# The expert stage of a fused attention and expert-layer kernel: fewer padded rows, rows loaded already transposed, the last routing moved beside the first tiles

### Which function is being tuned?

```python
# x (4, 512, 256), ctx_768 (4, 512, 192); E = 8 experts, M = 1024, K = 2
def attn(q_in, c, Wq, bq, Wk, bk, Wv, bv):
    query, key, value = q_in @ Wq + bq, c @ Wk + bk, c @ Wv + bv
    return softmax(query @ key.T / sqrt(256)) @ value          # per batch, one head

def ffn(x, Wr, W1, b1, W2, b2):
    probs = softmax(einsum('bsh,eh->bse', x, Wr))
    top_v, top_i = top_k(probs, 2)
    top_v = top_v / top_v.sum(-1, keepdims=True)
    out = zeros_like(x)
    for e in range(8):
        w_e = where(top_i == e, top_v, 0.0).sum(-1)
        h = gelu(einsum('bsh,mh->bsm', x, W1[e]) + b1[e])      # exact gelu
        y = einsum('bsm,hm->bsh', h, W2[e]) + b2[e]
        out = out + y * w_e[..., None]
    return out

x = x + attn(layernorm(x), ctx_768, ...)
x = x + ffn(layernorm(x), ...)
```

### What was edited?

A tile may now be either 256 rows of one expert or two blocks of 128 rows of different experts. Five tiles of 256 rows are made from the first three batches alone ("early"); from what is left and the fourth batch come eleven more tiles of 256 rows and seven single blocks of 128, which fill three tiles of two experts and a last tile of one block. So there are 16 + 3 + 1 = 20 tiles with 16*256 + 7*128 = 4,992 rows, where there were 23*256 = 5,888. The rows are split once, by GpSimd before they are written, into float16 high and low parts of the same size in bytes; a tile's rows are read by a transposing DMA straight into `xT`, and a second DMA fetches the four values beside each row. The transposes on TensorE and the split by VectorE are gone from each tile. The layer norm, logits, ranks and places of the fourth batch are worked out during tiles 0 to 2, its rows are written after the output of tile 1, and a second table for the late tiles follows after tile 2. The gate's exponentials move from ScalarE to a power on GpSimd. The loops over tiles are written out. The padding of a region points at spare output rows, and rows that a tile has again get a gate of 0.

The core of the diff (blank lines dropped, `...` where lines are left out):

```diff
-TILES = (2 * N + E * (TR - 1)) // TR
...
+EARLY = -(-(2 * (B - 1) * LQ - E * (TR - 1)) // TR)
+BLOCKS = (2 * N - EARLY * TR + E * (P - 1)) // P
+SINGLES = E - 1
+PAIRS = (BLOCKS - SINGLES) // 2
+LATE = PAIRS + SINGLES
+SLOTS = EARLY + LATE
+SEG = 2 * E
+XB = 2
+MB = 4
+def expert_tiles():
+    pairs = [(s,) for s in range(EARLY + PAIRS)]
+    singles = list(range(EARLY + PAIRS, SLOTS))
+    return pairs + [tuple(singles[k:k + 2]) for k in range(0, SINGLES, 2)]
...
+TILES = expert_tiles()
+NTILES = len(TILES)
+def is_pair(t):
+    return TILES[t][0] < EARLY + PAIRS
+def halves(t):
+    return 2 if is_pair(t) else len(TILES[t])
+BEFORE = [sum(halves(k) for k in range(t)) for t in range(NTILES + 1)]
...
+        xT = sm("xT", [P, XB, 2 * DC, TR], F16)
...
+            def load_rows(t):
+                if t >= XB:
+                    sp.wait_ge(h_full, QUARTERS * (t - XB + 1))
+                if t >= MB:
+                    sp.wait_ge(added, 16 * BEFORE[t - MB + 1])
+                wide = TR if is_pair(t) else P
+                for r, slot in enumerate(TILES[t]):
+                    first = sp.value_load(row_of[0:1, slot:slot + 1], min_val=0, max_val=E * REGION - wide)
+                    sp.dma_start_transpose(xT[:, t % XB, :, r * P:r * P + wide],
+                                           rows[bass.ds(first, wide), 0:D].bitcast(F16)).then_inc(xt_in[t % XB], 16)
+                    sp.dma_start(xm[:, t % MB, r:r + wide // P, :],
+                                 rows[bass.ds(first, wide), D:ROW].rearrange("(h p) d -> p h d", p=P)).then_inc(meta_in[t % MB], 16)
             sp.wait_ge(tables_ready, 1)
+            sp.wait_ge(pads_set, 16 * E)
+            sp.wait_ge(sent[0], 16 * QT * 4)
+            sp.wait_ge(sent[1], 16 * QT * 2)
+            load_rows(0)
+            load_rows(1)
+            sp.wait_ge(low_ready, UNITS)
+            sp.dma_start(b2_sb[:], b2.partition_broadcast(P)).then_inc(b2_in, 16)
+            for t in range(2, EARLY):
+                load_rows(t)
+            sp.wait_ge(tables_ready, 2)
             for i in range(2):
-                sp.wait_ge(sent[i], 16 * NT)
+                sp.wait_ge(sent[i], 16 * QT * 4)
+            for t in range(EARLY, NTILES):
+                load_rows(t)
+            sp.wait_ge(spare_set, 16)
...
+                high, low = (send[b % 2][:, :, k * (D // 2):(k + 1) * (D // 2)].bitcast(F16) for k in range(2))
+                nc.gpsimd.tensor_copy(high, xn2[:]).then_inc(row_split, 1)
+                pool.wait_ge(row_split, 2 * b + 1)
+                nc.gpsimd.tensor_tensor(low, xn2[:], high, ALU.subtract).then_inc(row_split, 1)
...
+                nc.gpsimd.tensor_tensor(ratio[:], euler[:], gap[:], ALU.pow).then_inc(ratio_ready, 1)
...
+            second_over_first(B - 2)
+            send_rows(B - 2, 0)
+            send_rows(B - 2, 1)
             rsqrt(1, B - 1, ln2_var, ln2_rstd)
-            for b in range(B - 2, B):
-                send_rows(b, 0)
-                send_rows(b, 1)
+            split_rows(B - 1)
+            def scatter(t):
+                for r in range(halves(t)):
+                    pool.wait_ge(y_ready, BEFORE[t] + r + 1)
+                    if r == 0 or not is_pair(t):
+                        pool.wait_ge(added, 16 * (BEFORE[t] + r))
+                    pool.indirect_dma_start(out=out, out_offset=bass.IndirectOffsetOnAxis(
+                                                ap=xm[:, t % MB, r, META - 1:META].bitcast(I32), axis=0),
+                                            in_=y2[:, t % 2, r, :], in_offset=None, compute_op=ALU.add).then_inc(added, 16)
+            pool.wait_ge(stored, 16 * (B - 1))
+            pool.wait_ge(spare_set, 16)
+            scatter(0)
+            second_over_first(B - 1)
+            scatter(1)
+            send_rows(B - 1, 0)
+            send_rows(B - 1, 1)
+            for t in range(2, EARLY):
+                scatter(t)
             pool.wait_ge(stored, 16 * B)
-            pool.wait_ge(spare_set, 16)
-            def scatter(t, u):
-                if not isinstance(t, int) or t:
-                    pool.wait_ge(added, t * 32)
-                for r in range(2):
-                    pool.wait_ge(y_ready, t * 2 + (r + 1))
-                    pool.sem_inc(half_done, 1)
-                    pool.indirect_dma_start(out=out, out_offset=bass.IndirectOffsetOnAxis(ap=idx[:, u, r:r + 1], axis=0),
-                                            in_=y2[:, u, r, :], in_offset=None, compute_op=ALU.add).then_inc(added, 16)
-            scatter(0, 0)
-            with pool.Fori(1, TILES - 1, 2) as t:
-                for k in range(2):
-                    scatter(t + k, (k + 1) % 2)
+            for t in range(EARLY, NTILES):
+                scatter(t)
...
-            turn_normal(B - 1)
             add_all(UNITS - 2)
...
-            def turn_tile(t, slot):
-                wait_rows(pe, t, slot)
-                for c in range(DC):
-                    for r in range(2):
-                        i = nc.tensor.transpose(xT_ps[:, c * TR + r * P:c * TR + (r + 1) * P],
-                                                xt[:, slot, r, c * P:(c + 1) * P], ident[:])
-                i.then_inc(turned, 1)
-            def hidden(t, e):
-                pe.wait_ge(xs_ready, t + 1)
+            def hidden(t, experts):
+                pe.wait_ge(xt_in[t % XB], rows_in(t))
+                wide = TR if is_pair(t) else P
                 for m in range(MC):
-                    k = 0
-                    for w, r in ((w1h, xh), (w1h, xl), (w1l, xh)):
-                        for c in range(DC):
-                            at = c * M + m * P
-                            i = nc.tensor.matmul(h_ps[m // MQ][:, (m % MQ) * TR:(m % MQ + 1) * TR],
-                                                 w[:, bass.ds(e, 1), at:at + P].rearrange("p a n -> p (a n)"),
-                                                 r[:, c, :], start=(k == 0), stop=(k == 3 * DC - 1))
-                            k += 1
+                    for r, e in enumerate(experts):
+                        k = 0
+                        for w, x_at in ((w1h, 0), (w1h, DC), (w1l, 0)):
+                            for c in range(DC):
+                                at = c * M + m * P
+                                to = (m % MQ) * TR + r * P
+                                i = nc.tensor.matmul(h_ps[m // MQ][:, to:to + wide],
+                                                     w[:, bass.ds(e, 1), at:at + P].rearrange("p a n -> p (a n)"),
+                                                     xT[:, t % XB, x_at + c, r * P:r * P + wide],
+                                                     start=(k == 0), stop=(k == 3 * DC - 1))
+                                k += 1
                     if m % MQ == MQ - 1:
                         i.then_inc(h_full, 1)
...
+            pe.wait_ge(tables_ready, 1)
+            now = experts_of(0)
             pe.wait_ge(low_ready, UNITS)
-            tile(0, 1)
-            tile(1, 0)
-            with pe.Fori(2, TILES - 2, 2) as t:
-                for k in range(2):
-                    tile(t + k, (k + 1) % 2)
-            tile(TILES - 1, None)
+            for t in range(NTILES):
+                hidden(t, now)
+                if t == 0:
+                    turn_normal(B - 1)
+                    logits(B - 1)
+                if t == 1:
+                    ranks(B - 1)
+                if t == EARLY - 1:
+                    pe.wait_ge(tables_ready, 2)
+                then = experts_of(t + 1) if t + 1 < NTILES else None
+                second(t, now)
+                now = then
...
+            for t in range(NTILES):
+                if t == EARLY:
+                    act.wait_ge(tables_ready, 2)
                 gelus(t)
-                act.wait_ge(warmed, (t + 3) // 2)
-                gelus(t + 1)
+                if t == 0:
+                    turned_rows("x2t", B - 1)
+                    take_logits(B - 1)
...
+                link(nc.vector.scalar_tensor_tensor(out=others[:], in0=first_one[:], scalar=LEAST,
+                                                    in1=less_top[:], op0=ALU.mult, op1=ALU.add))
+                nc.vector.tensor_reduce(gap[:], others[:], AX.X, ALU.max).then_inc(gap_ready, 1)
+                dve.wait_ge(gap_ready, b + 1)
...
+            def early_table():
...
+                nc.vector.tensor_tensor(row_of[:, 0:EARLY], early_at[:], slot_row[:], ALU.add).then_inc(tables_ready, 1)
...
+            def late_table():
+                end = nextrow[:, B, :]
...
+                nc.vector.tensor_copy(row_of[:, EARLY:SLOTS], late_start[:]).then_inc(tables_ready, 1)
...
             aggregate(1, B - 1, stats2_ready, ln2_var)
+            early_table()
             scale(UNITS - 3)
-            ln2_apply(B - 1)
             low(UNITS - 4)
             scale(UNITS - 2)
-            route_logits(B - 1)
-            route_first(B - 1)
-            route_second(B - 1)
```

(97 more changed lines are left out.)

373 lines of the change are left out of this document (197 added, 176 removed).

### What did one profiled run look like?

One profiled execution on the slowest core, in us unless ns is written; L12 is line 12 of the kernel. 1 busy time (PEld: TensorE's weight loads), 2 busy tenths in 40 slices (PEclk: granted clock), 3 DMA queues, 4 the chain that ended last, 5 costly groups with the idle time before them and its releaser, 6 DMA issues.

```text
span 478.9 us, 9857 instructions
## 1 busy us (share of the span) xinstructions
PE 411.0 (86%) x2876; PEld 317.9 (66%) x2877; DVE 319.3 (67%) x895; ACT 198.8 (42%) x339; POOL 142.2 (30%) x133
## 2 busy tenths in 40 slices
PE   3989899779898654039999999999999999999991
PEld 1345547436465543028888888888888888888880
DVE  2104755876769575917777777777777777777771
ACT  0214956775667464203443343333333434343330
POOL 8200300304253446800333222222223333222222
PEclk9999999999989975559999999999999999999997
DMA  7930037227534715240233332222222233332211
GB/s 241 327 117 0 22 117 247 90 88 237 203 121 130 258 65 167 78 144 1 46 50 67 53 53 44 46 44 44 44 44 44 44 49 62 56 54 44 44 22 23
DMA packets 32482, 43.46 MB, mean 91 GB/s; under 512 B 3088, under 2 KB 27920, under 8 KB 32336
## 3 DMA queue, kind: packets, MB, share of 16 engines
q1 hardware_dynamic: 19840, 27.24, 19.5%
q0 software_dynamic: 8880, 12.69, 13.8%
q10 hardware_dynamic: 3744, 3.31, 2.0%
HBM read 28.45 MB, written 14.78 MB: 90 GB/s over the span
## 4 chain that ended last, share of the span: by engine, by line
PE 73%; DVE 11%; ACT 4%; issue 4%; DMA 4%; POOL 2%; SPq 1%; POOLq 1%; DVEq 0%; ACTq 0%
PE o_ps L653 25%; PE s_ps L633 12%; PE t_ps L633 12%; PE proj L473 5%; PE s_ps L507 4%; PE o_ps L526 4%; PE proj L621 3%; PE proj L465 3%; DVE w2l L953 2%; PE proj L494 2%; POOL rows L404 2%; DMA xt<-rows 2%; PE proj L481 2%; PE t_ps L517 1%; DMA w2l<-ctxT 1%
## 5 line engine op out<-in xcount | busy, mean ns | idle before, releaser
L436 POOL DMA_INDIRECT out<-y,idx x46 | 72.5, 1576 | 196.7 <-DVE y L1189 189.7
L826 ACT ACTIVATE g<-s_ps,b_sb,down 128x256 f32<-128x256 f32 x92 | 46.9, 560 | 157.1 <-PE s_ps L633 157.1
L653 PE MATMUL o_ps<-w2h,gl 128*128 x368 | 100.3, 273 | 0.0
L653 PE MATMUL o_ps<-w2h,gh 128*128 x368 | 100.3, 273 | 0.0
L653 PE MATMUL o_ps<-w2l,gh 128*128 x368 | 100.3, 273 | 0.0
L1157 DVE TENSOR_SCALAR gh<-g,up 128x512 f16<-128x512 f32 x92 | 44.8, 486 | 40.9 <-ACT g L826 40.1
L1159 DVE SCALAR_TENSOR_TENSOR gl<-g,up,gh 128x512 f16<-128x512 f32 x92 | 69.1, 751 | 3.3
L826 ACT ACTIVATE g<-t_ps,b_sb,down 128x256 f32<-128x256 f32 x92 | 46.9, 559 | 13.5 <-PE t_ps L633 13.5
L404 POOL DMA_INDIRECT rows<-send,place x32 | 39.1, 1222 | 34.2 <-DVE place L1010 25.6
L653 PEld LDWEIGHTS o_ps<-w2l,gh 128*128 128x128 f16 x368 | 36.0, 98 | 4.2
L653 PEld LDWEIGHTS o_ps<-w2h,gl 128*128 128x128 f16 x368 | 36.0, 98 | 4.2
(11 more groups left out here) (160 smaller groups left out, 681.8 us busy)
## 6 DMA issues: line engine op xcount, KB each, us to landing
staged<-W1T SPq DMA_DIRECT2D x8, 1024.0 KB
staged<-W2T SPq DMA_DIRECT2D x8, 1024.0 KB
xt<-rows SPq DMA_DIRECT2D x23, 260.0 KB, 2.7
rows<-send POOLq DMA_DIRECT2D x8, 260.0 KB, 8.2
out<-x_sb ACTq DMA_DIRECT2D x4, 512.0 KB
w2l<-ctxT SPq DMA_DIRECT2D x4, 256.0 KB
x_sb<-x SPq DMA_DIRECT2D x2, 512.0 KB, 10.6
x_sb<-x ACTq DMA_DIRECT2D x2, 512.0 KB, 5.3
```

Of the source, the lines that this page charges most:

```text
L436: pool.indirect_dma_start(out=out, out_offset=bass.IndirectOffsetOnAxis(ap=idx[:, u, r:r + 1], axis=0), in_=y2[:, u, r, :], in_offset=None ...
L653: i = nc.tensor.matmul(y_ps[r][:, 0:D], l[:, m, r * P:(r + 1) * P], w[:, bass.ds(e, 1), m * D:(m + 1) * D].rearrange("p a n -> p (a n)"), ...
L826: i = nc.scalar.activation(g[:, m, :], h_ps[s][:, (m % MQ) * TR:(m % MQ + 1) * TR], ACT.Gelu, bias=b1_sb[:, bass.ds(e, 1), m:m + 1].rearra ...
```

### What were the times without the change?

| | |
|---|---|
| median of 3 runs | 478.15 us (478.12 to 479.55) |
| span of the profiled execution | 478.9 us |
| TensorE, matmul | 411.0 us busy, 86% |
| TensorE, weight load | 317.9 us busy, 66% |
| VectorE | 319.3 us busy, 67% |
| ScalarE | 198.8 us busy, 42% |
| GpSimd | 142.2 us busy, 30% |
| second-layer matmuls, line 653 | 24.8% of the chain of waits |

### What happened to the run time?

Faster: a run takes 6.2% less time than it did.

The changed kernel takes 449.07 us (median of 4 runs, 446.18 to 452.12), against 478.41 us of the kernel before beside it: a ratio of 0.9377, 95% interval 0.9328 to 0.9426. Executions of one and the same kernel differ here by several us (446.18 to 452.12 for this one), so where two medians lie within a few us of each other, the rows of the traces decide what a variant did.

The account below looks back on a forecast made before the run. TensorE was taken to bound the expert stage: first matmul at 195, plus 210.5 of tile work, 2.7 and 14 given back, 13 of tail and 3 of allowance, gave 438 us, with a range of 424 to 462.

Parts of the forecast that it names:

- the tail: After the last matmul: 11.3 us before; scatters of single blocks in series may add 2, so 13 us.
- the allowance: Added to the whole sum: 3 us for written-out code and a few more waits.
- the earlier start: Start of the expert stage: weights near 192, early rows near 189, first matmul near 195 instead of 211.82.
- given back: Tiles 0 to 2: 2.7 us for the first tile's slow half, 4 us of added TensorE work, about 10 of waits.
- the tile work: Expert stage on TensorE: 23 tiles taking 256 us before; large tiles, mixed tiles and last block sum to 210.5 us after.
- 16 tiles of 256 rows: Large tiles of the expert stage: 10.5 us each without the transposes, 168 us.
- three mixed tiles and the block: End of the expert stage: mixed tiles 11.5 us each, 34.5 together; last single block, gelu and split uncovered, 8 us.
- The rival forecast: Expert stage: a tile's transposing DMA takes say 13 us, 20 loads pace the stage, 481 us; slower overall had 0.07.

### Why was the prediction right, and where its terms were off?

The forecast was 438 us with a range of 424 to 462; 449.07 was measured. The direction and the size held, the likeliest value was 11 us low. Four of the six terms came out longer than forecast, by 13.9 us together, the tail and the allowance shorter by 4.2, so little of the nearness is luck. The sum itself let the 16.8 us of the earlier start and the 16.7 us given back cancel, which left the tile work as the gain, and that is how it came.

**The main cause of the gain is the number of padded rows.** With the late part made of tiles of 256 rows only, 23 tiles in all and everything else as changed, the kernel took 478.31 us, against 449.07 with the blocks of 128 rows; it was 0.9894 of the kernel before (0.9836 to 0.9951). In the trace three mixed tiles and one block, 45.9 us, stand in place of seven tiles of 10.64 us (74.5 us), which makes 28.6 us, nearly the whole gain of 29.3 us. The earlier start, the missing transposes and the split by GpSimd give some 5 us (1.1%) together by that ratio; the two sums overlap by 4 us, less than the runs of one kernel differ.

The terms of the sum against the profiled execution, in us:

| term | expected | measured |
|---|---|---|
| first matmul of the stage at | 195 | 197.15 |
| 16 tiles of 256 rows | 16 x 10.5 = 168 | 16 x 10.64 = 170.2 |
| three mixed tiles and the block | 42.5 | 390.18 to 436.1, 45.9 |
| given back in tiles 0 to 3 | 2.7 + 14 = 16.7 | 65.3 - 4 x 10.64 = 22.8 |
| from the last matmul to the end | 13 | 11.8 |
| allowance | 3 | 0 |
| sum | 438 | 447.9 |

**Given back: the term most out of size, 6.1 us.** Waits and added work were well sized: 4.8 us in tile 0, 3.7 in tile 1, 4.8 in tile 3, 13.3 against the 14 expected. What the forecast lacked is that each of these stretches was followed by a second layer at a granted clock of 0.64, 0.63 and 0.71: 2.6, 2.7 and 2.1 us more than the 5.38 us at full clock. With the first layer of tile 0, 2.0 us, that is 9.4 us where 2.7 were forecast for the start alone. That the clock follows the waits, and is not left over from the start, is shown for tiles 1 and 3: with GpSimd's power ahead of the first output, tile 1 lost its wait and its second layer fell from 8.13 to 5.26 us at a clock of 1.00, while tile 3, its wait unchanged, took 8.31 us. With the second table in VectorE's gaps tile 3 lost its wait and its second layer ran at 1.00, and the kernel took 443.02 us. How much is lost varies: in another execution of the unchanged kernel the layers of tiles 1 and 3 lost 1.1 and 1.3 us, not 2.7 and 2.1.

**Start: nearly right, but dearly bought.** The forecast expected the weights near 192 and the transposing load somewhat above 2.65 us. The weights came at 197, because the staging transfer of the last one ended only at 188.8 us and its square, scale, high and low part follow one another; the load (3.3 us in the median, issued at 190.5) was done before. What the overlap itself is worth was measured by undoing it: with all routing, writes and the late table ahead of the stage the first matmul came at 220.46, 23.3 us later, and the kernel took 454.75 us against 450.19. The overlap gives 23.3 us and takes back some 19. That start at 220.46 is 8.6 us later than the kernel before's 211.82, with the last rows sent 11.7 us later than there (213.41, not 201.75), so a part of what the overlap hides came with the change. Another 2 us went in the attention stage: GpSimd's split holds up VectorE (1.22 us instead of 0.18 for one operation in each of two batches); without the low part the last residual came 2.2 us earlier.

**Large tiles: 0.14 us of the 0.52 came back as a wait.** The second layer takes 5.38 us instead of 5.24. In the timeline the gap, 0.15 us beyond the usual spacing, stands ahead of its 13th matmul, which needs the third split; before, the transposes stood between the layers and covered it. That cause is read from the trace and was not tested by a run.

**Mixed tiles: 13.4 to 13.8 us, not 11.5.** The forecast looked to weight loads; the first 48 matmuls of 128 columns take 57 ns each with their loads, so these did not show. In the next 48 they take 84 ns, and 1.3 us pass before the second layer. The limit is that the weights' addresses are worked out from registers: with fixed addresses a mixed tile took 12.06 us, while reading the expert numbers earlier only moved the pause into the first layer (13.13 and 13.78 us, kernel 450.32 us). The rest above 11 us is the way through the gelu and the split.

**The rival forecast, that the transposing load sets the pace,** did not come to pass: 3.3 us from issue to landing against 10.6 us a tile. The tail after the last matmul was 11.8 us against 11.3 before, so the outputs of single blocks, one behind the other, cost little; putting the mixed tiles ahead of the large late ones changed the time by less than its spread (447.06 us).

### What carries over to other kernels?

Count the padding first: rows that the tile shape adds cost the full rate of the bottleneck engine, and taking 896 rows of padding out of 5,888 rows was worth more here (28.6 us) than the whole overlap of the routing (some 5 us). At 10.64 us for 256 rows the 896 rows would be 37 us, by estimate; the difference went into mixed tiles that take 13.4 to 13.8 us. Work moved beside a saturated TensorE must go where the helping engine waits for TensorE anyway; put behind the results of a tile it opens a hole, and the hole costs 1 to 3 us more at the lower clock. Putting the same moved work in such gaps and into the wait for the last weights, with GpSimd's split out of VectorE's way and the mixed tiles ahead of the large late ones, took another 14.6 us off (435.60 us), for the same operations.

### What did the runs show of the hardware?

Waits of 3.4 to 4.8 us of TensorE were followed by second layers of 6.5 to 8.3 us at a mean granted clock of 0.63 to 0.80, that is partly at 1.2 instead of 2.4 GHz, although TensorE was busy throughout. In tile 0 the same came (7.9 and 8.0 us at 0.64, in two executions) behind 4.8 us in which TensorE was idle only 1.4 us and otherwise ran eight transposes and 16 matmuls of 8 columns; the waits of 1.3 us in the mixed tiles, between wide matmuls, left the clock at 1.00.

The clock can also fall in the attention stage. The windows from 60 to 80 us of the changed kernel and of the variant with the expert numbers read earlier, whose instructions there are the same:

```profile
60.00:80.00 20.00, 18.64 (x79) 11.10 (x78) 11.00 (x25) 13.01 (x19) 6.11 (x3) 1.00 0.54 177
```

```profile
60.00:80.00 20.00, 18.85 (x54) 9.44 (x54) 12.29 (x30) 9.47 (x13) 4.17 (x3) 0.76 0.38 122
```

In the second everything after it is 5 us later, up to the first matmul of the stage (202.48 against 197.15). The trace of the variant with 23 tiles has 0.76 in this window too, and its first matmul at 203.92. What makes the clock fall there in one execution and not in the other stayed open.

VectorE and GpSimd hold each other up: operations of VectorE with two inputs in SBUF took 1.22, 1.28 and 2.16 us instead of 0.18 to 0.19 beside GpSimd's split and ended within 0.05 us of it, while an operation just ahead of the first, with one of its two inputs in PSUM, kept its 0.17 us beside the same GpSimd operation. GpSimd pays too: that operation took 4.05 us with a large two-input operation of VectorE (2.67 us) beside it, and 2.12 us elsewhere.
